# Waits, order and halves at three places of a two-layer Macaron kernel

### Which function is being tuned?

```python
x = L0_attn_x                                     # (1, 2048, 128), float32
x = x + 0.5 * _L0_ffn_ref(_layernorm(x), ...)     # top-1 routed, 8 experts, 512 wide
x = x + _L0_attn_ref(_layernorm(x), ...)          # "small": 16 heads of 8, v = k
x = x + 0.5 * _L0_ffn_ref(_layernorm(x), ...)
x = x + 0.5 * _L1_ffn_ref(_layernorm(x), ...)     # Top-2 "c": 8 experts, 128 wide
x = x + _L1_attn_ref(_layernorm(x), ...)          # "wide": 16 heads of 64
x = x + 0.5 * _L1_ffn_ref(_layernorm(x), ...)     # Top-2 "d"

def _L0_attn_ref(x, Wk, Wq, Wo, bo):
    k = v = heads(x @ Wk); q = heads(x @ Wq)
    dot = einsum('bhqd,bhkd->bhqk', q * scale, k * scale)
    return merge(einsum('bhqk,bhkd->bhqd', softmax(dot), v)) @ Wo + bo

def _L1_ffn_ref(x, router_w, w1, w2):
    weights, indices = top_k(softmax(x @ router_w.T), 2)
    hidden = relu(einsum('nc,ecf->nef', x, w1))
    out_all = einsum('nef,efc->nec', hidden, w2)
    return sum(take(out_all, indices) * weights[:, :, None], axis=1)
```

### What does the change do?

It does four things. In both Top-2 layers each addition increments the semaphore and waits for the addition of the same place in the step before, where a step's four additions waited once for all four of the step before; the other engines' counts are multiplied by four. In seven blocks of small attention (6 and 9 to 14) the sums, the projection and the query rows are issued as two halves of 256 columns, behind steps 1 and 2, 5 and 6, 8 and 9; the routing count of block 9 goes from step 6 to step 7. In Top-2 "d" the last block's sums are issued ahead of the gate logits and its division ahead of the choice of gates. ScalarE's exponential for the gates goes from behind Relu 1 to behind Relu 3.

```diff
@@ Top-2 (the same in both layers)
-                if n >= 1:
-                    dve.wait_ge(added, n)
                 for i in range(TPC):
                     t = c * TPC + i
-                    last = nc.vector.scalar_tensor_tensor(
+                    if n >= 1:
+                        dve.wait_ge(added, (n - 1) * TPC + i + 1)
+                    nc.vector.scalar_tensor_tensor(
                         out=k.x[:, t, :], in0=ps[:, 4 + n % 3, i * P:(i + 1) * P], scalar=weight[:, t, e:e + 1],
-                        in1=k.x[:, t, :], op0=ALU.mult, op1=ALU.add)
-                last.then_inc(added, 1)
+                        in1=k.x[:, t, :], op0=ALU.mult, op1=ALU.add).then_inc(added, 1)
@@ def down(n)
                 if n >= 3:
-                    pe.wait_ge(added, n - 2)
+                    pe.wait_ge(added, (n - 2) * TPC)
@@ small attention
+    HALF = CH // 2
-            def row_tile(n, bank):
+            def row_tile(n, bank, halves=(0, 1)):
                 side, _, c = tiles[n]
-                nc.tensor.matmul(ps[:, bank, :], w.w_copies[:, side, group_of(n), :], k.xnT[:, c * CH:(c + 1) * CH],
-                                 start=True, stop=True).then_inc(projected, 1)
+                first, behind = halves[0] * HALF, (halves[-1] + 1) * HALF
+                last = nc.tensor.matmul(ps[:, bank, first:behind], w.w_copies[:, side, group_of(n), :],
+                                        k.xnT[:, c * CH + first:c * CH + behind], start=True, stop=True)
+                if behind == CH:
+                    last.then_inc(projected, 1)
-            def sums(it):
+            def sums(it, halves=(0, 1)):
                 pe.wait_ge(acc_copied, it + 1)
-                nc.tensor.matmul(ps[:, EPI, :], w.sum_row[:], weighted[:], start=True, stop=True).then_inc(sums_done, 1)
+                for i in halves:
+                    cols = slice(i * HALF, (i + 1) * HALF)
+                    last = nc.tensor.matmul(ps[:, EPI, cols], w.sum_row[:], weighted[:, cols], start=True, stop=True)
+                if halves[-1] == 1:
+                    last.then_inc(sums_done, 1)
-            def project(it):
+            def project(it, halves=(0, 1)):
                 pe.wait_ge(attended_ready, it + 1)
-                for i in range(TPC):
+                for i in range(halves[0] * TPC // 2, (halves[-1] + 1) * TPC // 2):
...
+                    in_halves = not guarded and it > 0 and len(made) <= 1 and it not in ROUTED
+                    if in_halves and kt in (1, 2):
+                        sums(it - 1, (kt - 1,))
+                    if in_halves and kt in (5, 6):
+                        project(it - 1, (kt - 5,))
+                    if in_halves and made and kt in (8, 9):
+                        next_rows(made[0], it, (kt - 8,))
-                    if it - 1 in ROUTED and kt == 6:
+                    if it - 1 in ROUTED and kt == (7 if in_halves else 6):
                         count(ROUTED[it - 1], it)
@@ Top-2 "d": ScalarE, VectorE, TensorE
-                if n == 1:
+                if n == 3:
                     top.weigh_gates(act, 0)
...
             def second_layer():
+                divide(NI - 1)
                 top.shift(dve, 0, EPI)
                 top.choose(dve, 0)
                 for n, (c, e) in enumerate(steps):
-                    if n == 1:
-                        divide(NI - 1)
...
                 up(0)
                 up(1)
+                sums(NI - 1)
                 pe.wait_ge(x_added, NI - 1)
                 top.logits(pe, 0, EPI)
-                sums(NI - 1)
```

More of the change, by code:

```diff
@@ L907, in _ @@
                 dve.wait_ge(down_done, n + 1)
-                if n >= 1:
-                    dve.wait_ge(added, n)
                 for i in range(TPC):
                     t = c * TPC + i
-                    last = nc.vector.scalar_tensor_tensor(
+                    if n >= 1:
+                        dve.wait_ge(added, (n - 1) * TPC + i + 1)
+                    nc.vector.scalar_tensor_tensor(
                         out=k.x[:, t, :], in0=ps[:, 4 + n % 3, i * P:(i + 1) * P], scalar=weight[:, t, e:e + 1],
-                        in1=k.x[:, t, :], op0=ALU.mult, op1=ALU.add)
-                last.then_inc(added, 1)
+                        in1=k.x[:, t, :], op0=ALU.mult, op1=ALU.add).then_inc(added, 1)
                 if e == E - 1:
-                    dve.wait_ge(added, n + 1)
+                    dve.wait_ge(added, (n + 1) * TPC)
                     for t in range(c * TPC, (c + 1) * TPC):
@@ L1346, in chunk_values, with next_rows @@
                 value_tile(c, EPI)
-            def next_rows(n, it):
+            def next_rows(n, it, halves=(0, 1)):
+                if halves[0] == 1:
+                    row_tile(n, EPI, halves)
+                    return
                 if it >= 1:
@@ L1358, in next_rows @@
                 pe.wait_ge(rows_ready, n)
-                row_tile(n, EPI)
+                row_tile(n, EPI, halves)
             def score(out, it, h, kt, last):
@@ L1390, in weigh @@
                 last.then_inc(pv_done, 1)
-            def sums(it):
+            def sums(it, halves=(0, 1)):
                 pe.wait_ge(acc_copied, it + 1)
-                nc.tensor.matmul(ps[:, EPI, :], w.sum_row[:], weighted[:], start=True, stop=True).then_inc(sums_done, 1)
-            def project(it):
+                for i in halves:
[4 more added lines that the diff above has]
+            def project(it, halves=(0, 1)):
                 pe.wait_ge(attended_ready, it + 1)
-                for i in range(TPC):
+                for i in range(halves[0] * TPC // 2, (halves[-1] + 1) * TPC // 2):
                     last = nc.tensor.matmul(ps[:, EPI, i * P:(i + 1) * P], attended[:, i * P:(i + 1) * P],
                                             w.wo[:, place_of(it)[1], :], start=True, stop=True)
-                last.then_inc(out_done, 1)
+                if halves[-1] == 1:
+                    last.then_inc(out_done, 1)
             def turn_routed(c, it):
@@ L1486, in pe_program @@
                         turn(arriving + 1, EPI)
-                    if not guarded and it > 0 and kt == 1:
+                    in_halves = not guarded and it > 0 and len(made) <= 1 and it not in ROUTED
[5 more added lines that the diff above has]
+                        next_rows(made[0], it, (kt - 8,))
+                    if not guarded and not in_halves and it > 0 and kt == 1:
                         sums(it - 1)
-                    if not guarded and it > 0 and kt == 4:
+                    if not guarded and not in_halves and it > 0 and kt == 4:
                         project(it - 1)
-                    if it - 1 in ROUTED and kt == 6:
+                    if it - 1 in ROUTED and kt == (7 if in_halves else 6):
                         count(ROUTED[it - 1], it)
@@ L1496, in pe_program @@
                         next_rows(made[(kt - 7) // 3], it)
-                    if not guarded and len(made) == 1 and kt == (7 if it else 12):
+                    if not guarded and not in_halves and len(made) == 1 and kt == (7 if it else 12):
                         next_rows(made[0], it)
@@ L1750, in _ @@
             for c in range(NCH):
-                sp.wait_ge(added, (c + 1) * E)
+                sp.wait_ge(added, (c + 1) * E * TPC)
                 sp.dma_start(k.dram["out"].rearrange("b (t p) m -> p (b t) m", p=P)[:, c * TPC:(c + 1) * TPC, :],
```

### Where does the old version spend its time?

The page is one execution under the profiler, slowest core; times in us unless marked ns, Lnnn a source line. Parts: engine busy times, 40 slices in busy tenths (PEclk is TensorE's granted clock), DMA queues, the critical chain, the costliest instruction groups (busy, mean ns, idle before and its releaser), DMA issues.

```text
span 1914.7 us, 33328 instructions
## 1 busy us (share of the span) xinstructions
PE 1771.6 (93%) x13970; PEld 718.7 (38%) x13970; DVE 1102.9 (58%) x1721; ACT 1159.2 (61%) x1336; POOL 85.7 (4%) x95
## 2 busy tenths in 40 slices
PE   1689999999998539799999999999999999999998
PEld 1633332333233427433333333333333333333356
DVE  3063232432123237476767777776767676778877
ACT  1369999999997213555555555555555555555542
POOL 4320000010000130100000000000000000000000
PEclk7889999999999669999999999999999999999999
DMA  7100000000000112000000000000000000000000
GB/s 210 53 16 1 1 1 1 1 12 1 1 1 1 43 31 46 1 1 2 1 1 1 1 1 1 1 2 1 1 1 1 1 1 1 1 2 1 1 1 24
DMA packets 35681, 22.72 MB, mean 12 GB/s; under 512 B 12355, under 2 KB 32334, under 8 KB 35522
## 3 DMA queue, kind: packets, MB, share of 16 engines
q1 hardware_dynamic: 33474, 16.54, 3.3%
q0 software_dynamic: 2048, 3.93, 0.7%
HBM read 13.39 MB, written 7.34 MB: 11 GB/s over the span
## 4 chain that ended last, share of the span: by engine, by line
PE 57%; DVE 1%; issue 0%; ACT 0%; DVEq 0%
PE banks L1930 23%; PE banks L1957 23%; PE banks L1980 2%; PE banks L1972 2%; PE banks L2035 2%; PE banks L2006 1%; PE banks L2012 1%; PE banks L2057 1%; PE banks L2070 1%; DVE x_tokens L1881 1%; PE banks L2019 0%; PE banks L985 0%; DVE s_a_inverse L1843 0%; PE banks L2047 0%; PE banks L2025 0%
## 5 line engine op out<-in xcount | busy, mean ns | idle before, releaser
L1779 ACT ACTIVATE s_a_probs<-banks 128x1024 f32<-128x1024 f32 x512 | 524.7, 1025 | 421.9 <-PE banks L1930 414.7
L1930 PE MATMUL banks<-s_a_q_rows,s_a_k_rows 64*64 64x512 f32 x4096 | 534.9, 592 | 2.1 <-PEq L1575 1.8
L1957 PE MATMUL banks<-s_a_probs,s_a_values 64*64 64x512 f32 x4096 | 532.7, 591 | 0.7 <-DVE s_a_weighted L1839 0.7
L1900 DVE TENSOR_TENSOR s_a_part_sum<-s_a_probs,s_a_part_sum 128x1024 f32<-128x1024 f32 x384 | 452.7, 1222 | 79.5 <-ACT s_a_probs L1779 79.4
L1168 ACT ACTIVATE s_a_probs<-banks 128x1024 f32<-128x1024 f32 x512 | 476.7, 1066 | 25.7 <-PE banks L1363 25.6
L1388 PE MATMUL banks<-s_a_probs,s_a_v_strip 128*32 128x512 f32 x2048 | 273.4, 606 | 0.4 <-ACT s_a_probs L1168 0.2
L1957 PEld LDWEIGHTS banks<-s_a_probs,s_a_values 64*64 64x64 f32 x4096 | 153.6, 133 | 288.6 <-issue 265.4
L1930 PEld LDWEIGHTS banks<-s_a_q_rows,s_a_k_rows 64*64 64x64 f32 x4096 | 149.8, 133 | 259.7 <-issue 246.4
L1363 PE MATMUL banks<-s_a_q_rows,s_a_k_rows 32*128 32x512 f32 x1024 | 188.5, 495 | 0.7 <-ACT s_a_probs L1168 0.3
L1363 PEld LDWEIGHTS banks<-s_a_q_rows,s_a_k_rows 32*128 32x128 f32 x1024 | 81.8, 181 | 217.1 <-ACT s_a_probs L1168 159.5
L1843 DVE RECIPROCAL s_a_inverse<-banks 128x512 f32<-128x512 f32 x32 | 107.4, 3358 | 88.4 <-PE banks L1972 88.4
(11 more groups left out here) (334 smaller groups left out, 1304.4 us busy)
## 6 DMA issues: line engine op xcount, KB each, us to landing
t_w_all<-in_L_ffn_w_dram SPq DMA_DIRECT2D x1, 2048.0 KB, 12.2
x_tokens<-in_L_attn_x_dram SPq DMA_DIRECT2D x4, 256.0 KB, 3.8
t_slot_rows_a<-t_token_rows SPq DMA_DIRECT2D x1, 1024.0 KB, 5.9
t_slot_rows_b<-t_token_rows SPq DMA_DIRECT2D x1, 1024.0 KB, 18.7
t_w_all<-in_L_ffn_w_dram SPq DMA_DIRECT2D x2, 512.0 KB, 5.3
s_t_dispatched_rows_a<-t_slot_rows_a SPq DMA_DIRECT2D x4, 256.0 KB, 3.7
t_expert_rows_a<-s_t_expert_rows_a SPq DMA_DIRECT2D x8, 128.0 KB, 1.8
s_t_dispatched_rows_b<-t_slot_rows_b SPq DMA_DIRECT2D x4, 256.0 KB, 4.0
```

The costliest lines, as they stand in the source:

```text
L1779: nc.scalar.activation(probs[:, n % PROBS, :, :], ps[:, bank:bank + 2, :], ACT.Exp, scale=SCALE)\
L1900: nc.vector.tensor_tensor(part_sum[:, j % 2, :, :], probs[:, (it * NT + j) % PROBS, :, :], other, ALU.add)\
L1930: ins = nc.tensor.matmul(ps[half(c), bank, :], k_rows[half(s), par, kt * P + D * c:kt * P + D * (c + 1)], q_rows[half(s), it % 2, :], star ...
L1957: last = nc.tensor.matmul(ps[half(s), ACC + r, :], values[half(r), pair % 2, j, half(s)], probs[half(r), n % PROBS, s, :], start=(j == 0), ...
```

### What were the times without the change?

| | before |
|---|---|
| median of 3 runs | 1915.79 us |
| lowest, highest | 1915.64, 1919.01 us |
| profiled execution, its time | 1916.49 us |
| its span in the trace | 1914.7 us |
| PE busy | 1771.6 us, 93% |
| ACT busy | 1159.2 us, 61% |
| DVE busy | 1102.9 us, 58% |
| mean granted clock of TensorE | 0.963 |

### What was predicted before the run?

ScalarE was taken to set the pace in small attention, TensorE in both Top-2 layers. Savings of 4.2 + 2.7 + 0.4 + 0.3 = 7.6 us gave 1908.2 us, expected within 1904.0 to 1912.5.

### What happened to the run time?

The edit hardly moved the run time (-0.39%).

| | before | after |
|---|---|---|
| median | 1918.32 us (9 runs) | 1910.76 us (9 runs) |
| lowest, highest | 1915.64, 1920.09 us | 1910.17, 1911.00 us |
| profiled execution, its time | 1916.49 us | 1911.00 us |
| its span in the trace | 1914.7 us | 1909.3 us |

The ratio is 0.9961 with a 95% interval of 0.9951 to 0.9972, so by the ratio the change takes off 7.5 us (5.4 to 9.4). The runs of before now include six taken beside the changed kernel and scatter over 4.5 us; those of after scatter over 0.8 us. The two profiled executions differ by only 5.4 us in span.

What follows compares the result with a forecast made beforehand.

Steps and rivals of the forecast that it cites:

- 4.2 us from three observations: Small attention: halved insertions hold TensorE for less than ScalarE rides out, giving back about 0.6 us a block over seven.
- The reserve that it allowed for second halves: Small attention: 0.1 to 0.15 us of idle time left per pair, as TensorE has caught up most of the first half.
- The small gain in Top-2 "c": Top-2 "c", where TensorE was taken to set the pace: 0.3 us counted.
- The step that failed: Top-2 "d": division ahead of the choice of gates fills time in which VectorE waits; 0.9 + 1.4 + 0.4 = 2.7 us go.
- 0.4 us for the waits: End of Top-2 "d": tile-by-tile waits close gaps between steps in the last twelve additions, 3.59 us behind TensorE; some 0.4 us.
- The stall of 1.37 us: Top-2 "d": two steps' `down` start 1.37 us late, from VectorE's queue left by reciprocal and multiplication; 1.4 us to go.
- the slow pair of `down` steps: Top-2 "d": two steps' `down` take 2.36 us where others take 1.95, blamed on the same queue; 0.4 us to go.
- the wait of the projection: Start of Top-2 "d": projection waits 0.89 us for the division, which starts only behind the first additions; 0.9 us to go.

### Why was the prediction right, and where its steps missed?

The prediction said 1908.2 us from a baseline of 1915.8, 7.6 us less. The median is 1910.76 us, 7.6 us less than the median of 1918.3 us that nine runs gave for the kernel before. The total agrees partly by luck: two steps were right, one was wrong, and the baseline moved. Two further series of the kernel before, taken beside other runs, had medians of 1917.8 us (22 runs) and 1917.1 us (13 runs), against which the gain is 7.0 and 6.3 us.

**The main cause of the measured gain is the halving of TensorE's insertions in seven blocks of small attention.** With the halves alone, and nothing else of the change, small attention was 4.16 us shorter in the trace, the same as with the whole change, of 5.4 us between the two first profiles; timed, the kernel took 1912.85 us, 0.9974 of before. The prediction said 4.2 us from three observations: ScalarE sets the pace, a whole insertion of 1.05 us leaves it idle for 0.32 us, so it rides out about 0.73 us, and a half takes about 0.6 us. The half took 0.63 us. The reserve that it allowed for second halves, 0.1 to 0.15 us of idle time per pair, is what the trace shows: first halves leave ScalarE no idle time, second halves leave 0.11 to 0.14 us, and a block's idle time falls from 1.0 to 0.37 us. With the insertions left whole and issued one or two steps later, where the second halves stand, the gaps of 0.32 to 0.36 us stayed and the kernel took 0.9997 of before. So it is the size and not the place.

**The small gain in Top-2 "c" was right**: 0.3 us forecast, 0.31 us in the trace. Three traces with the wait for the whole step took 105.83 to 105.95 us there and three with the tile-by-tile waits 105.61 to 105.63 us. Two others with the wait for the whole step took 107.27 and 108.04 us, since the clock came back later at the start of that stretch, so only traces with the same course of the clock show the 0.3 us.

**The step that failed is that in Top-2 "d" the new order would give 2.7 us and that its side effects are free.** The whole last stretch, from the end of the last block of wide attention to the last store, won 0.95 us in the trace where 2.7 us for the order and 0.4 us for the waits, 3.1 us, were forecast. Six traces of that stretch tell the parts apart (the clock is that at its start, behind the gate logits):

| kernel | clock | last stretch |
|---|---|---|
| before, first profile | full | 66.56 us |
| before, second profile | half for 3.4 us | 68.14 us |
| new order alone | half for 3.4 us | 66.59 us |
| tile-by-tile waits alone | full | 64.99 us |
| the change (order, waits, halves) | half for 3.4 us | 65.61 us |
| the change with the logits in three groups | full | 63.92 us |

At the full clock the waits took off 1.57 us, where 0.4 us were forecast for them, and the order, on top of them, 1.07 us, where 2.7 us were forecast. The half clock, which the forecast did not have, cost 1.58 to 1.69 us and left 0.95 us. Two parts of the step were wrong.

- The forecast took TensorE's work between the end of wide attention and the first `down` as unchanged. The two traces with the new order and the logits in one stretch both show a half clock (0.50 to 0.51, the 1.2 GHz level) for 3.4 us. It begins 1.2 us behind the 2.7 us of 8-column logits, and the first `down` came 1.79 us later than in the first trace of before. With two `up` tiles placed between the logits, otherwise the changed kernel, the clock stayed full and the first `down` came 1.69 us earlier. The Trainium skill, page "TensorE: Matmul & The Clock Gate", section "Part 1: The HAM clock gate (the "warmup" mystery)", says that the array's clock follows how busy the array has lately been, and that the place where it changes at a kernel's start differs between executions. The traces fit this in the middle of a kernel: in three of the seven with the logits in one stretch the clock fell at their end or up to 1.2 us behind, and the unchanged kernel kept its clock there in one profile and lost it in another, at a price of 1.58 us. That the new order makes the half clock more likely, and that spreading the logits prevents it, is not shown: two traces and one trace stand for them.
- The stall of 1.37 us and the slow pair of `down` steps behind it were counted for the order, as the queue that the division had left. The waits removed them. With the tile-by-tile waits alone, the division still in its old place, that wait fell from 1.37 to 0.39 us, and the pair took 2.16 us instead of 2.36. With the order changed too it was 0.38 us, and 0.37 us at the full clock, so once the waits are in, the order adds nothing there. What stands directly in front is the normalization, 2.95 us of small operations on VectorE, and the additions behind it. With the new order and without the waits the wait was 0.76 us, but there TensorE came 0.6 us later by the half clock; what the order alone does to it at the full clock no run shows.

What the order does give is the wait of the projection: 1.07 us at the full clock, near the 0.9 us forecast for that wait. In the changed kernel the half clock took more than that back: 65.61 us, 0.62 us more than with the waits alone.

**Why the medians differ by more than the first two profiles.** The first profile of before was one of its shorter executions. The second one, 2.4 us longer, had lost 1.58 us to the half clock at the same place; against it the changed kernel's span is 7.8 us shorter, and against the first 5.4 us. The measured interval, 5.4 to 9.4 us, holds both. Where the half clock is met before and after, Top-2 "d" wins 68.14 - 65.61 = 2.5 us, which comes near the 3.1 us forecast for a reason that the forecast did not have. How many of the longer executions of before meet it is not known: in one without it, the kernel with whole insertions at later steps, Top-2 "c" took 107.27 us instead of 105.92, so part of the scatter lies elsewhere.

Open: how often the order before keeps the full clock (four of its five profiles did, counting the kernels that leave this part as it was), and whether the new order ever does with the logits in one stretch. That it always meets the half clock would fit its narrow scatter, 0.8 us in nine runs and 1.3 us in ten with the order alone against 4.7 us in 22 runs of before and 3.3 to 3.5 us in the three other kernels with the old order, but two profiles don't show it.

### What carries over to other kernels?

Where one engine sets the pace and another slips work in between, read from the timeline how much it rides out (length of the insertion less the idle time behind it), and cut the insertion below that, with a step between the pieces; moving the whole insertion did nothing here. Count on a small loss at the second piece, here 0.12 us, when one step isn't enough to catch up. Where an engine falls behind in a chain of dependent updates, let each update wait for its own predecessor only. And before moving work around a stretch of very small matmuls, look at the granted clock there in more than one profile, since one execution may show the full clock by luck. Wide matmuls between the small ones are worth a try; here one trace with them kept the full clock.

### What did the runs show that was not expected?

- 24 records of 8 columns, 2.7 to 2.9 us long between dense matmuls, were followed by 3.4 us at the 1.2 GHz level in three traces, though TensorE shows as 100% busy throughout, and by none in four other traces with the same records. It cost 1.58 to 1.79 us.
- One kernel, unchanged, met this in one profile and not in another, and differed by 2.1 us in Top-2 "c" besides; a stage comparison of two single profiles can be wrong by that much unless the granted clock is compared first.
- Waiting for the addition of the same tile instead of for the whole step took twelve 128x128 additions from 3.59 to 3.19 us, though each now carries an increment and a wait of its own.
- The timeline joins instructions over short pauses: a row of 24 exponentials held three pauses of 0.11 to 0.13 us, which only the idle time of the group and the busy time of a narrow window showed.
